# Output bias added to x by GpSimd for tiles 10 to 17, keys squared by ScalarE, query weights issued earlier

### What does this kernel compute?

```python
# x: (4, 4096, 1024) float32; each core has 2048 rows and a halo of two tiles
x = x + 0.5 * ffn(layernorm(x))       # stage a
x = x + attn(layernorm(x))            # stage b: window of 128 to both sides, 16 heads of 64, rope
x = x + 0.5 * ffn(layernorm(x))       # stage c

def ffn(x):                           # x_prev: x shifted by one row
    xr = mu_r * x + (1 - mu_r) * x_prev
    xk = mu_k * x + (1 - mu_k) * x_prev
    return sigmoid(xr @ W_r) * (square(relu(xk @ W_k)) @ W_v)

def attn(x):
    q, k, v = split(x @ Wqkv + Wqkv_bias)
    q, k = rope(q), rope(k)
    return softmax(q @ k.T / 8 + window_mask) @ v @ Wo + Wo_bias
```

### What does the change do?

GpSimd adds the full bias row `borep` to x of tiles 10 to 17 once their second layernorm is applied, and those tiles' output products have eight matmuls, not nine; the stores of their x wait for that addition and stand later in SyncE's order. ScalarE squares the keys of pairs 3 to 8 of stage a. The last query weights are issued ahead of two reciprocals. Two further edits: pairs 0 and 1 change places in the second half of the first receptances, and the last value product of the kernel is done in two halves of 256 columns, each with its own bank, gate and store.

```diff
+BIASED = 10
@@ opening
-            + half(u[0][1], 1) + half(u[1][1], 1) + half(u[2][1], 1)
+            + half(u[1][1], 1) + half(u[0][1], 1) + half(u[2][1], 1)
@@ psum_plan
+    rotate(("rest",), every)
+FINAL, REST = ("vc", LAST, 1, 1), ("rest",)
@@ gpsimd_program
+        def add_bias(r):
+            if r == BIASED:
+                for h in range(2):
+                    g.wait_ge(*emptied(("bo", h)))
+            x = x_at("a", r)
+            g.tensor_tensor(x[:, :], x[:, :], borep[:, :], ALU.add)._wait_ge(S["appl2"], r + 1).then_inc(S["biased"], 1)
...
             if p < LAST:
                 for t in range(2):
                     rstd("a", 2 * p + 2 + t)
+            if p == LAST:
+                load_q(5)
             for t in range(2):
                 rstd2(2 * p - 2 + t)
+            if 2 * p - 4 >= BIASED:
+                for t in range(2):
+                    add_bias(2 * p - 4 + t)
...
-            load_q(p - 3)
+            if p < LAST:
+                load_q(p - 3)
+        for t in range(2):
+            add_bias(14 + t)
         for t in range(2):
             rstd2(16 + t)
+        for t in range(2):
+            add_bias(16 + t)
@@ sync_program, store_x1
-                y.wait_ge(*emptied(("va", r // 2, r % 2, 1)))
+                if r >= BIASED:
+                    y.wait_ge(S["biased"], r - BIASED + 1)
+                else:
+                    y.wait_ge(*emptied(("va", r // 2, r % 2, 1)))
@@ sync_program, pairs 3 to 8 of stage a
             for t in range(2):
-                store_x1(2 * p - 2 + t)
+                if 2 * p - 2 < BIASED:
+                    store_x1(2 * p - 2 + t)
             for t in range(2):
                 store_l2(2 * p - 2 + t)
+            for t in range(2):
+                if 2 * p - 4 >= BIASED:
+                    store_x1(2 * p - 4 + t)
...
         for r in (2, 3):
             load_l2(r)
         for t in range(2):
-            store_x1(16 + t)
-        for t in range(2):
             store_l2(16 + t)
+        for t in range(4):
+            store_x1(14 + t)
@@ sync_program, the end
-        for h in range(2):
-            store_out(17, h)
+        store_out(17, 0)
+        for q in range(2):
+            y.wait_ge(*emptied(REST if q else FINAL))
+            y.dma_start(...)          # 256 columns each
@@ scalar_program, pairs 3 to 8 of stage a
             relu("a", p, 0)
             relu("a", p, 1)
+            square("a", p, 0)
+            square("a", p, 1)
...
             relu("a", p, 2)
             relu("a", p, 3)
+            square("a", p, 2)
+            square("a", p, 3)
@@ vector_program: the same squares leave it
-            square("a", p, 0)
...
-            square("a", p, 1)
...
-            square("a", p, 2)
-            square("a", p, 3)
@@ tensor_program, out_proj
-                mm = t.matmul(ps[:, :], attn_fm[r % 2][:, c, :], wo[:, c, 512 * h:512 * (h + 1)],
-                              start=(c == 0), stop=False)
+                mm = last = t.matmul(ps[:, :], attn_fm[r % 2][:, c, :], wo[:, c, 512 * h:512 * (h + 1)],
+                                     start=(c == 0), stop=(r >= BIASED and c == 7))
...
-            last = t.matmul(ps[:, :], share[:, :], bo2[:, 512 * h:512 * (h + 1)], start=False, stop=True)
+            if r < BIASED:
+                last = t.matmul(ps[:, :], share[:, :], bo2[:, 512 * h:512 * (h + 1)], start=False, stop=True)
```

More of the change, by code:

```diff
@@ L189, in build_nc @@
     l2_tm = [at(f"l2t{i}", [128, DM], F16, U0 + 78336 + 2 * K * i) for i in range(2)]
-    borep = at("borep", [128, DM], F32, U0 + 82432)
-    bo2 = at("bo2", [128, DM], F16, U0 + 85760)
+    borep = at("borep", [128, DM], F32, U0 + 85760)
+    bo2 = at("bo2", [128, DM], F16, U0 + 83456)
     l3_tm = at("l3t", [128, DM], F16, U0 + 81408)
@@ L235, in build_nc @@
              "stat_a", "rstd_a", "appl_a", "mixk_a", "mixr_a", "sq_a", "stat2", "rstd2", "appl2", "sl3",
-             "stat_c", "rstd_c", "appl_c", "mixk_c", "mixr_c", "sq_c", "ropek", "ropeq", "rowmax", "gated", "ident", "warm", "blank", "scaled", "diff", "left", "inverse", "clear"]
+             "stat_c", "rstd_c", "appl_c", "mixk_c", "mixr_c", "sq_c", "ropek", "ropeq", "rowmax", "gated", "ident", "warm", "blank", "scaled", "diff", "left", "biased", "inverse", "clear"]
     names += [f"gwk{i}" for i in range(4)] + [f"gq{i}" for i in range(6)] + [f"full{b}" for b in range(8)] + [f"ev{b}" for b in range(8)]
@@ L606, in sync_program @@
         store_out(16)
-        for h in range(2):
-            store_out(17, h)
+        store_out(17, 0)
+        for q in range(2):
+            y.wait_ge(*emptied(REST if q else FINAL))
+            y.dma_start(out_d[15 * 128:16 * 128, 512 + 256 * q:768 + 256 * q], x_at("c", 17)[:, 512 + 256 * q:768 + 256 * q]
+                        ).then_inc(S[f"so{XC[8] + 1}"], 16)
         for sl in range(8):
             users = [q for q in XC if XC[q] == sl - sl % 2]
-            y.wait_ge(S[f"so{sl}"], 16 * (len(users) + (1 if sl == XC[8] + 1 else 0)))
+            y.wait_ge(S[f"so{sl}"], 16 * (len(users) + (2 if sl == XC[8] + 1 else 0)))
         for i in range(8):
@@ L783, in scalar_program @@
         for h in range(2):
-            for p in range(3):
+            for p in (0, 1, 2) if h == 0 else (1, 0, 2):
                 for t in range(2):
@@ L963, in gate @@
             v.wait_ge(*emptied(("r" + st, p, t, h)))
+            if key == FINAL:
+                for q, which in enumerate((key, REST)):
+                    part, xq = bank(which)[:, 0:256], x_at(st, 17)[:, 512 + 256 * q:768 + 256 * q]
+                    step(v.scalar_tensor_tensor(part, bufs[st]["r_sb"][place(st, p)][:, 1, 512 + 256 * q:768 + 256 * q], 1.0,
+                                                part, ALU.add, ALU.mult)._wait_ge(*full(which)))
+                    v.tensor_tensor(xq, part, xq, ALU.add)._wait_ge(S["dve"], own[0]
+                                                                   ).then_inc(evac_sem(which), 1)
+                return
             if (st, p, t) == ("a", 0, 0):
@@ L1238, in recept @@
             key = ("r" + st, p, i, h)
-            if st == "a" and p == 0 and i == 1 - h:
+            if st == "a" and (p, i) == (h, 1 - h):
                 t.wait_ge(S[f"gwr{h}"], 16)
@@ L1264, in values @@
             ps = open_bank(key) if opens else bank(key)
+            if key == FINAL:
+                for q, part in enumerate((key, REST)):
+                    for c in range(8):
+                        last = t.matmul(bank(part)[:, 0:256], bufs[st]["kfm"][place(st, p)][:, c, 128 * i:128 * (i + 1)],
+                                        wv[:, c, 768 - 256 * (1 - q):1024 - 256 * (1 - q)], start=(c == 0), stop=(c == 7))
+                        if c == 0:
+                            into_open(part, last)
+                    last.then_inc(S[f"full{FILL[part][0]}"], 1)
+                return
             for c in range(8):
```

### What did one profiled run look like?

How to read it: one execution, slowest core, us unless ns; L and a number is a source line. 1 busy time by engine, 2 the same in 40 slices (tenths; PEclk the granted TensorE clock), 3 DMA queues, 4 the chain that set the end, 5 groups by cost and what they waited for, 6 DMA issues and landing times.

```text
span 715.8 us, 15330 instructions; the slowest of 8 cores (707.4 to 715.8 us)
## 1 busy us (share of the span) xinstructions
PE 676.0 (94%) x5634; PEld 415.9 (58%) x5634; DVE 574.1 (80%) x1182; ACT 368.6 (51%) x716; POOL 299.6 (42%) x362
## 2 busy tenths in 40 slices
PE   0899999999997999999999999999998999999997
PEld 0764555565456665657565657574753655566663
DVE  4875988898877688888888888888998777777873
ACT  3643344414435686677777767666863313333321
POOL 4310233303311197979798888797610000111100
PEclk9999999999998999999999999999999999999999
DMA  8999799988799469989898979897999844444221
GB/s 185 151 184 169 221 202 219 211 166 160 141 186 169 74 134 177 193 175 200 173 198 166 205 158 185 165 187 155 221 227 160 210 154 109 128 147 122 100 74 59
DMA packets 207529, 118.55 MB, mean 166 GB/s; under 512 B 175168, under 2 KB 190144, under 8 KB 207456
## 3 DMA queue, kind: packets, MB, share of 16 engines
q1 hardware_dynamic: 191280, 102.64, 62.9%
q0 software_dynamic: 16176, 14.94, 16.3%
HBM read 57.01 MB, written 32.77 MB: 125 GB/s over the span
## 4 chain that ended last, share of the span: by engine, by line
PE 44%; DVE 19%; DMA 13%; issue 9%; ACT 7%; POOL 6%; SPq 1%; DVEq 0%; POOLq 0%; ACTq 0%
PE psum L1247 9%; PE psum L1219 9%; PE psum L1266 7%; PE psum L1297 7%; ACT P L747 6%; PE psum L1287 5%; DMA PT<-P 5%; DMA wk<-wk 3%; DVE psum L967 3%; PE psum L1309 3%; DMA wqq<-wqkv 3%; DMA lnfa<-lta 2%; DVE P L1087 2%; DVE nmx L1079 2%; PE psum L1345 2%
## 5 line engine op out<-in xcount | busy, mean ns | idle before, releaser
L747 ACT ACTIVATE P<-psum,nmx 128x384 bf16<-128x384 f32 x272 | 136.0, 586 | 88.0 <-DVE nmx L1079 68.7
L290 POOL TENSOR_SCALAR mv<-mv 128x1 f32<-128x1 f32 x53 | 13.8, 261 | 313.1 <-DVE mv L866 235.3
L1079 DVE TENSOR_REDUCE nmx<-psum 128x2 f32<-128x768 f32 x136 | 123.0, 944 | 4.2 <-PE psum L1345 3.8
L351 POOL TENSOR_TENSOR rt<-raw,cosr 128x512 f16<-128x512 f16 x60 | 73.9, 1232 | 48.2 <-ACT raw L698 41.0
L1087 DVE TENSOR_TENSOR P<-P,masks 128x1024 bf16<-128x1024 bf16 x68 | 68.2, 1003 | 26.2 <-ACT P L747 26.0
L355 POOL TENSOR_TENSOR rt<-raw,sinr 128x512 f16<-128x512 f16 x60 | 77.2, 1287 | 0.0
L1219 PE MATMUL psum<-xka,wk 128*128 128x256 f16 (+1 forms) x576 | 63.6, 274 | 5.2 <-DMA wk<-wk 5.2
L1297 PE MATMUL psum<-l2f,wqq 128*128 128x256 f16 (+1 forms) x576 | 63.0, 263 | 4.5 <-DMA wqq<-wqkv 4.5
L698 ACT ACTIVATE raw<-psum,qkb_sb 128x256 f16<-128x256 f32 (+2 forms) x144 | 58.4, 484 | 16.8 <-PE psum L1297 15.8
L1297 PE MATMUL psum<-l2f,wqk 128*128 128x256 f16 (+1 forms) x576 | 66.8, 272 | 0.0
L1309 PE MATMUL psum<-wo,atfm 128*128 128x512 f16 x272 | 64.4, 380 | 0.9 <-DMA atfm<-attm 0.9
(11 more groups left out here) (122 smaller groups left out, 1039.6 us busy)
## 6 DMA issues: line engine op xcount, KB each, us to landing
xa<-x SPq DMA_DIRECT2D x17, 512.0 KB, 11.0
x<-xa SPq DMA_DIRECT2D x17, 512.0 KB, 6.7
xp<-x SPq DMA_DIRECT2D x17, 512.0 KB, 4.3
x<-xp SPq DMA_DIRECT2D x17, 512.0 KB, 3.3
xc<-x SPq DMA_DIRECT2D x16, 512.0 KB, 4.6
out<-xc SPq DMA_DIRECT2D x15, 512.0 KB, 2.8
ln<-l2t SPq DMA_DIRECT2D x18, 256.0 KB, 7.8
wk<-wk POOLq DMA_DIRECT2D x4, 512.0 KB, 23.3
```

Of the source, the lines that this page charges most:

```text
L351: g.tensor_tensor(AP(rt[0], ofs, tok(1)), AP(src, ofs, tok(1)), AP(cosr, ofs, [[256, 128], [0, 2], [1, 128 * n]]), ALU.mult)._wait_ge(*emp ...
L747: a.activation(P[n % 2][:, 384 * j:384 * (j + 1)], pb[j][:, 0:384], AF.Exp, bias=nmx[:, i:i + 1])._wait_ge(S["rowmax"], 2 * n + j // 2 + 1 ...
L1079: v.tensor_reduce(nmx[:, 4 * (n % 2) + 2 * b:4 * (n % 2) + 2 * b + 2], AP(psum, 1024 * b, [[4096, 128], [512, 2], [1, 384]]), AX.X, ALU.ma ...
```

### How long did it take before?

| what | us |
|---|---|
| median of 3 runs (714.13 to 719.99) | 717.03 |
| the profiled execution, its own time | 717.43 |
| its span on the slowest core (core 2; the others 707.4 to 711.3) | 715.8 |
| TensorE busy (share of the span) | 676.0 (94%) |
| VectorE busy | 574.1 (80%) |
| ScalarE busy | 368.6 (51%) |
| GpSimd busy | 299.6 (42%) |
| VectorE's last step at the end of the chain of waits | 0.69 |

### What did the forecast say?

TensorE was taken to bound the kernel through the first and attention stages, except at their border. Gains of 1.5 (border), 3.5 (ninth products) and 0.7 us (end) sum to 5.7, hence 711.5 us; range 703 to 719 us.

### What happened to the run time?

Change in run time: +0.62%.

The changed kernel took 721.77 us (median of 10 runs) against 715.97 us: the ratio is 1.0062, 95% interval 1.0035 to 1.0089. Measured a second time it was 1.0132 (1.0076 to 1.0188; 725.76 us, median of 4, against 718.36 us). It is slower, by 0.6 to 1.3%. The medians are over all executions and the ratios over the fast ones alone (in the others the cores of a die ran some per cent longer), so a ratio is not the quotient of two medians. The profiled execution took 719.58 us; its slowest core is core 1, with a span of 718.0 us (the others 711.0 to 716.8).

What follows compares the result with a forecast made beforehand.

Steps and rivals of the forecast that it cites:

- the wait for query weights: Border of first and attention stage: TensorE's 4.49 us idle before the first query product should vanish, weights issued some 12 us earlier.
- the net of the border: Between first stage and attention: 1.5 us won, not 4.5, with first scores at about 236 to 241 us against 237.76.
- the new wait: Clearing of `vaug` waits for stores of tiles 14 and 15, issued at 222 to 227 us; it starts at about 228 to 232.
- VectorE's own chain: From clearing to first scores: about 10 of the 17 us are VectorE's own work.
- the first stage's 3.1 us: First stage, waits for squared keys: up to 3.1 us handed in, most of it swallowed by VectorE's chain at the border.
- the ninth products: Output products: 16 ninth products left out at 0.237 us each, 3.8 us, of which 3.5 should reach the end.
- the halved last product: End of the kernel: halving VectorE's last steps wins about 0.7 us.
- The adverse case: Stores of tiles 14 and 15 land near 240 us, scores start at 250: 725 us; slower by over 1% had chance 0.08.

### Why was the prediction wrong?

The forecast was 711.5 us, from 5.7 us won (1.5 at the border between the first stage and attention, 3.5 from ninth products of the output left out, 0.7 at the end; from 717.03 us that is 711.3, not 711.5); the kernel lost 4.4 us in its first measurement and 9.5 us (0.0132 of 718.4) in its second.

**The main cause** is a store that another engine waits for. VectorE clears the buffers of attention only when x of tiles 10 to 15 has been stored. The change lets the stores of tiles 12 to 15 wait for GpSimd's additions, and puts those of 14 and 15 behind two transposing loads and two layernorm stores in SyncE's queue, so that they go out near 220 us and not near 201 us. In the median of the cores, the clearing came 14.0 us after the start of the last value product of stage a and not 5.2 us, and the first scores at 239.8 us and not at 232.6 us. With these two stores alone moved ahead of the transposing loads, the kernel took 712.77 us (0.9971 of before, where the change was 1.0062). With the additions taken back and all else kept it took 709.61 us (0.9911). So 3 us of the loss stay with the stores moved, although that kernel has 16 products fewer than the one without additions: the stores still wait for the additions, and the clearing comes at 221.4 us and not at 216.7.

**Right: the wait for query weights vanishes.** The forecast let it vanish because the weights are issued earlier; it did, on every core. They were issued 18 us earlier, not 12.

**Wrong: what it was worth, and with it the net of the border.** The forecast set the new first scores (236 to 241 us forecast, 238.0 to 241.8 us measured) against 237.76 us, and counted 1.5 us won. Already by these numbers the middle of its range, 238.5, is 0.7 us later, so no gain follows from them. And that 237.76 is the slowest core's. On the eight cores of the kernel before, TensorE waited 4.5, 2.7, 1.9, 1.2, 0.6, 0.4, 0 and 0 us for these weights, and the first scores lay between 230.6 and 237.8 us, with the median at 232.6. The core with most to win from the early weights was the one that had been read; the seven others had 0 to 2.7 us to win, and all eight got the new wait. Against that median, the forecast's own 236 to 241 us is a loss of 3.4 to 8.4 us. This is the step that failed: 1.5 us won at the border were 7.3 us lost in the median of the cores. The new wait itself had been found and sized in the forecast. It put the clearing of the buffers at 228 to 232 us, measured at 224.4 to 228.2. Behind it, it put about 10 us of VectorE's own chain; 11.9 us were measured without additions, and 13.6 us in the changed kernel, where the lower clock adds 1.7 us to eight value products (3.60 us, not 1.90). It named the transposing loads and the additions as what holds the stores; what held them last were the layernorm stores of tiles 16 and 17.

**Roughly right: of the first stage's 3.1 us little reaches the end.** With the keys squared by ScalarE and not by VectorE, TensorE's wait for squared keys went from 3.1 to 0.8 us on the slowest cores, and the last value product starts 2.6 us earlier in the median. None of it reaches attention, whose start hangs on the stores. With the additions taken back, that product starts 3.5 us earlier, and the first scores 4.0 us.

**Oversized: the ninth products, 3.5 us of 3.8.** The forecast let nearly all of the 16 products left out show in the time. From the first scores to the last output product, 3.0 us came back against the kernel before in the first measurement and 0.5 us in the second. Against the kernel without additions, which differs by the 16 products there, it is 2.0 us in the first. The changed kernel also starts this stretch at the lower clock (0.50 up to 242 us on core 1); how much of the gain that takes was not measured.

**Oversized: the halved last product, 0.7 us.** VectorE ended 1.45 us behind TensorE's last product before (712.38 less 710.93) and 1.30 us after (714.80 less 713.50): the first half finds VectorE still busy with the product ahead of it. From TensorE's last product to the end of the span it is 4.9 us before and 4.5 us after, so 0.4 us. The chain of waits of the changed kernel, core 1, its last pieces (start, us, what):

```profile
712.55 0.57 issue
713.13 0.43 DVE psum L1001
713.56 0.02 issue
713.58 0.42 DVE xc L1003
714.01 0.35 DVE psum L1001
714.35 0.02 issue
714.38 0.42 DVE xc L1003
```

**Not foreseen: the additions' price on VectorE.** An addition on GpSimd can hold up a short VectorE instruction for about 2.3 us (last section). At the end of stage a TensorE waits 1.3 us for it, on all eight cores of the changed kernel and on none without additions.

**The adverse case** was named as the stores landing near 240 us. They landed near 226, and the kernel was slower all the same: in the kernel before, the first scores of the median core started 5 us ahead of those of the slowest core, with which the forecast compared.

What is left open is whether issuing the weights early costs anything while the border is bound by stores: with them late the kernel took 718.05 us, 1.0027 of before, but on one chip only. That the slowdown of VectorE by the additions explains the rest of the distance between the kernels with some and with no additions is read from traces, not tried by itself. The edits without the bias part gained 6.4 us together (0.0089 of 716.3); the forecast had 0.7 us for the last product and 1.5 us for the weights and squares less the new wait. Which of them gave the 6.4 us is open too.

### What carries over to other kernels?

Before a store is moved down a queue, look for whoever waits for its landing, which may be another engine that clears or overwrites a buffer that shares its place; an instruction whose idle time shows no releaser today can still have a wait that a later store would bring out. A wait read on the slowest core is that core's: read the same event on all cores before its removal is priced, and compare medians with medians. Work given to an engine that is idle still stands in the way of what is ordered behind it: each tile's addition took 2.3 us of GpSimd's time to save two products of 0.24 us on TensorE, and stood ahead of stores that the next stage starts from.

### What did the runs show of the hardware?

An addition of 128x1024 float32 on GpSimd took 2.34 us alone, and short VectorE instructions issued behind it took 2.26 and 2.37 us. The timeline of the changed kernel, core 1:

```profile
184.03 1.47 DVE L943 TENSOR_TENSOR xra<-lnfa 128x2048 f16<-128x2048 f16 x1 [3.21 <-DMA lnfa<-lta]
184.37 3.33 POOL L294 TENSOR_TENSOR xa<-xa,borep 128x1024 f32<-128x1024 f32 x1
...
185.53 4.15 DVE L956 TENSOR_SCALAR xka<-xra,mu_sb 128x256 f16<-128x256 f16 x8
...
191.00 7.16 PE L1257 MATMUL psum<-xka,wk 128*128 128x256 f16 x64 [1.29 <-DVE xka L960]
```

The three meet one after another. The addition takes 1.0 us more than its 2.34, about the time that VectorE's subtraction still needs; then the first of VectorE's eight multiplications takes 2.26 us where it takes 0.28 us by the median, and ends with the addition at 187.7; and TensorE waits 1.29 us for its keys. This wait is 1.27 to 1.30 us on each of the eight cores, and the kernel without additions does not have it. The four additions at 203.21 took 9.28 us, 2.32 each, and VectorE's gates on PSUM beside them took their usual 0.69 us. The Trainium skill, "SBUF — State Buffer", section "Who interferes with whom", has a rule for this: VectorE and GpSimd share a pair of ports, a VectorE operation in a two-port mode (which `tensor_scalar` can enter) contends with a GpSimd instruction, one with two SBUF inputs contends with a GpSimd instruction that reads SBUF, and the one that issues second is blocked until the first has finished. The same section says that a VectorE instruction with at most one SBUF input, outside those modes, does not contend. The trace agrees, with the numbers above: the addition is held by the subtraction, which has two SBUF inputs, the multiplication by the addition, and the gates, with one input in PSUM, by nothing. That the multiplication runs in a two-port mode no run here shows.

TensorE's clock fell after idle time and rose again after a stretch of work; on core 1 of the changed kernel it was read in windows of 1 us. TensorE stood idle for 4.94 us up to 229.06; the granted clock was 0.69 in the window from 228 us, 0.50 in the two from 229, and 1.00 again from 232, after 3.2 us of work. Then it stood idle for 4.16 us up to 236.46, and the clock was 0.50 in the six windows from 236 to 242, though TensorE was busy for 5.54 of these 6 us, and 0.98 in the next. So the second idle time was followed by 6 us at the lower level, 1.2 GHz, which is longer than the idle time itself.
